# DLRM tower on one core: one more feature taken by one-hot lookup, and Gram buffer, z buffers and packing per tile

## The diff under test

Feature 2 (a table of 1000 rows) is no longer gathered but looked up, as the fifth of set 0: 17 gathers a tile and nine lookups a wide. `ids_wide` has three slots in place of four. `gram` holds one tile in place of two; `z` is two buffers, each [pair half, chunk, sample], and each tile is packed by itself (nine DMAs a tile, of half the width). The small tables at the start land in `gram` (three slots) and in the second half of `embT` (three).

```diff
-SETS = ((12, 22, 19, 20), (8, 17, 26, 24))
+SETS = ((2, 12, 22, 19, 20), (8, 17, 26, 24))
-WIDE_SLOTS = 4
+WIDE_SLOTS = 3
-    SMALL_SLOTS = F * PAIR // (VCHUNKS * P)
+    SMALL_SLOTS = F * P // (VCHUNKS * P)
-        gram = sb("gram", [P, F, PAIR])
-        z = sb("z", [P, CHUNKS, PAIR])
+        gram = sb("gram", [P, F, P])
+        z = [sb(f"z{b}", [P, 2, CHUNKS, P]) for b in range(2)]
         def small(n):
-            return in_gram[:, n % SMALL_SLOTS]
+            at = n % (2 * SMALL_SLOTS)
+            room = (gram[0:VROWS] if at < SMALL_SLOTS else embT[0:VROWS, P:PAIR, :]).rearrange("p a b -> p (a b)")
+            at = at % SMALL_SLOTS * VCHUNKS * P
+            return room[:, at:at + VCHUNKS * P].rearrange("p (c d) -> p c d", c=VCHUNKS)
...
-            def pack(j, moved, at=0, width=PAIR, b=None, first=False):
-                if not first:
-                    sp.wait_ge(h1_done, M1 * j)
-                    if b is not None:
-                        load_bottom(j + 1, b)
-                sp.wait_ge(gram_moved, HALVES * moved)
-                for f, g, row, n in TRIPLES:
-                    sp.dma_start(z[row:row + n, :, at:at + width],
-                                 gram[g:g + n, f:f + CHUNKS, at:at + width]).then_inc(z_packed, 16)
+            def pack(j, p):
+                if j >= 2:
+                    sp.wait_ge(h1_done, M1 * (j - 1))
+                sp.wait_ge(gram_moved, HALVES * (2 * j + p + 1))
+                for f, g, row, n in TRIPLES:
+                    sp.dma_start(z[j % 2][row:row + n, p], gram[g:g + n, f:f + CHUNKS, :]).then_inc(z_packed, 16)
+            for j in range(NPAIR_TILES):
+                pack(j, 0)
+                if 1 <= j < LAST:
+                    sp.wait_ge(h1_done, M1 * j)
+                    load_bottom(j + 1, (j + 1) % 2)
+                if j < LAST:
+                    pack(j, 1)
             pack_last(sp, "sp")
...
             def move_gram(i, p, h, first=False):
-                if p == 0 and h == 0 and not first:
-                    act.wait_ge(z_packed, PACKED * i)
+                if h == 0 and not first:
+                    act.wait_ge(z_packed, PACKED * (2 * i + p))
                 move_gram_half(act, act.copy, gram_moved, i, p, h, range(NQUAD))
...
                 stage_lookup(0, n, True, int(n + WIDE_SLOTS >= NL))
+                if n == FIRST[1] - 1:
+                    act.wait_ge(low_cast, 2 * SMALL_SLOTS)
```

More of the change, by code:

```diff
@@ L122, in tower @@
         bottom = [sb(f"bottom{b}", [P, PAIR]) for b in range(2)]
-        gram = sb("gram", [P, F, PAIR])
-        in_gram = gram[0:VROWS].rearrange("p f s -> p (f s)")[:, 0:SMALL_SLOTS * VCHUNKS * P].rearrange(
-            "p (n c d) -> p n c d", n=SMALL_SLOTS, c=VCHUNKS)
+        gram = sb("gram", [P, F, P])
+        z = [sb(f"z{b}", [P, 2, CHUNKS, P]) for b in range(2)]
         def small(n):
-            return in_gram[:, n % SMALL_SLOTS]
-        z = sb("z", [P, CHUNKS, PAIR])
+            at = n % (2 * SMALL_SLOTS)
+            room = (gram[0:VROWS] if at < SMALL_SLOTS else embT[0:VROWS, P:PAIR, :]).rearrange("p a b -> p (a b)")
+            at = at % SMALL_SLOTS * VCHUNKS * P
+            return room[:, at:at + VCHUNKS * P].rearrange("p (c d) -> p c d", c=VCHUNKS)
         w1 = sb("w1", [P, CHUNKS + 1, H1])
@@ L208, in move_gram_half @@
             for c in quads:
-                s = P * p + (h * NQUAD + c) * PER_QUAD
+                s = (h * NQUAD + c) * PER_QUAD
                 ins = copy(gram[0:F, :, s:s + PER_QUAD],
@@ L223, in pack_last @@
         def pack_last(engine, queue):
-            engine.wait_ge(h1_done, M1 * LAST)
+            engine.wait_ge(h1_done, M1 * (LAST - 1))
             engine.wait_ge(last_moved, 2 * HALVES)
             for f, g, row, n in LAST_PACKS[queue]:
-                engine.dma_start(z[row:row + n, :, P:PAIR], gram[g:g + n, f:f + CHUNKS, P:PAIR]
+                engine.dma_start(z[LAST % 2][row:row + n, 1], gram[g:g + n, f:f + CHUNKS, :]
                                  ).then_inc(last_packed[queue], 16)
@@ L251, in _ @@
                 load_small(sp, SMALL_BY_ACT + n)
-            for n in range(SMALL_BY_ACT + WIDE_SLOTS, SMALL_SLOTS):
+            for n in range(SMALL_BY_ACT + WIDE_SLOTS, 2 * SMALL_SLOTS):
                 load_small(sp, n)
@@ L256, in _ @@
                 load_bottom(b, b)
-            for n in range(SMALL_SLOTS, NL):
-                sp.wait_ge(low_cast, n - SMALL_SLOTS + 1)
+            for n in range(2 * SMALL_SLOTS, NL):
+                sp.wait_ge(low_cast, n - 2 * SMALL_SLOTS + 1)
                 load_small(sp, n)
@@ L381, in look_up_phase, with mlp @@
                         turn(i, 0, m)
-            def mlp(j, b, width=PAIR, at=0, grams_of=None, turn_of=None, first=False, last=False):
+            def mlp(j, b, width=PAIR, tile=None, grams_of=None, turn_of=None, first=False, last=False):
                 if last:
@@ L389, in mlp @@
                 else:
-                    pe.wait_ge(z_packed, PACKED * (j + 1))
+                    pe.wait_ge(z_packed, PACKED * (2 * j + (2 if tile is None else 1)))
                 for m in range(M1):
@@ L396, in mlp @@
                     for k, n in enumerate(chunk_rows):
-                        x = z[0:n, k, at:at + width] if k < CHUNKS else bottom[b][:, at:at + width]
+                        tiles = slice(0, 2) if tile is None else slice(tile, tile + 1)
+                        x = z[b][0:n, tiles, k, :] if k < CHUNKS else bottom[b][:].rearrange(
+                            "d (t s) -> d t s", t=2)[:, tiles, :]
                         mm = pe.matmul(mlp_ps[m % 2][:, 0:width], w1[0:n, k, P * m:P * m + P], x,
@@ L445, in _ @@
             mlp(LAST, 1, P, 0)
-            mlp(LAST + 1, 1, P, P, last=True)
+            mlp(LAST + 1, 1, P, 1, last=True)
         @block.vector
@@ L489, in _ @@
                 build_onehot(0, n, 1, True)
-                if n == NL // 2:
+                if n == 2 * SMALL_SLOTS:
                     place_bottom(0, 0, True)
@@ L524, in _ @@
             turn_of_pair(LAST, 1, stage=False)
+            dve.wait_ge(z_packed, PACKED * (2 * LAST + 1))
             for h in range(HALVES):
@@ L637, in _ @@
             mlp(LAST - 1, PAIR * (LAST - 1), grams_of=LAST)
+            act.wait_ge(z_packed, PACKED * (2 * LAST + 1))
             for h in range(HALVES):
```

## What the kernel has to compute

```python
# 2048 samples; 26 tables of 1000 to 125000 rows x 128, float32; r_bottom_output 2048 x 128
e = jnp.stack([tbl_0[ids[:, 0]], ..., tbl_25[ids[:, 25]]], axis=1)      # 2048 x 26 x 128
all_emb = jnp.concatenate([bottom_output[:, None, :], e], axis=1)       # 27 features
gram = jnp.einsum('bfd,bgd->bfg', all_emb, all_emb)
z = gram[:, triu_i, triu_j]                                             # 351 pairs of each sample
h = jnp.concatenate([z, r_bottom_output], axis=1)
h = jnp.maximum(h @ W_top1 + b_top1, 0.0)                               # 479 -> 512
h = jnp.maximum(h @ W_top2 + b_top2, 0.0)                               # 512 -> 256
y = h @ W_top3                                                          # 256 -> 1
```

## Where the time went without the edit

| | us |
|---|---|
| median of three runs | 395.08 |
| the profiled execution | 397.84 |
| its span | 396.0 |
| PE busy | 321.9 (81%) |
| DVE busy | 229.0 (58%) |
| ACT busy | 149.9 (38%) |
| POOL busy | 279.0 (70%) |

### Profiler output for the unedited kernel

How to read it: one execution, slowest core, us unless ns; L and a number is a source line. 1 busy time by engine, 2 the same in 40 slices (tenths; PEclk the granted TensorE clock), 3 DMA queues, 4 the chain that set the end, 5 groups by cost and what they waited for, 6 DMA issues and landing times.

```text
span 396.0 us, 12415 instructions
## 1 busy us (share of the span) xinstructions
PE 321.9 (81%) x5364; PEld 253.6 (64%) x5364; DVE 229.0 (58%) x373; ACT 149.9 (38%) x280; POOL 279.0 (70%) x299
## 2 busy tenths in 40 slices
PE   0287777399998989699999979699999899449868
PEld 0165555377786768476867658476867677338657
DVE  1699999339368935588197806497297712211310
ACT  2224532345242534261525233261516243705232
POOL 5777777777777777777777777777777777777110
PEclk9999999679999999899999989899999999858998
DMA  5576774425422552226322632226323532232100
GB/s 135 180 185 189 191 201 102 132 53 131 124 68 56 131 126 68 56 61 165 80 66 65 163 85 68 56 63 164 81 66 75 150 83 68 62 89 55 43 21 0
DMA packets 32344, 39.15 MB, mean 99 GB/s; under 512 B 9274, under 2 KB 25313, under 8 KB 32292
## 3 DMA queue, kind: packets, MB, share of 16 engines
q0 software_dynamic: 9312, 18.94, 19.3%
q10 hardware_dynamic: 14038, 9.97, 10.3%
q1 hardware_dynamic: 8942, 9.47, 8.1%
HBM read 35.25 MB, written 0.01 MB: 89 GB/s over the span
## 4 chain that ended last, share of the span: by engine, by line
PE 30%; DVE 24%; POOL 15%; issue 12%; DMA 10%; SPq 7%; ACT 1%; POOLq 0%; DVEq 0%
DVE onehot L462 20%; POOL rows L310 15%; PE gram_ps L366 10%; PE mlp_ps L398 8%; PE looked_ps L340 7%; DMA ids_wide<-ids_looked 4%; DMA z<-gram 4%; SPq L276 3%; PE turned L352 3%; SPq L238 3%; DVE embT L220 3%; DMA rows<-tbl,ids_now 2%; DVE parts L480 1%; ACT gram L210 1%; SPq L228 1%
## 5 line engine op out<-in xcount | busy, mean ns | idle before, releaser
L310 POOL DMA_INDIRECT rows<-tbl,ids_now x288 | 275.1, 955 | 90.7 <-issue 84.2
L462 DVE TENSOR_SCALAR onehot<-ids_wide,row_number 128x513 fp32r<-128x513 int32 x256 | 172.4, 738 | 41.7 <-PE looked_ps L340 30.8
L340 PE MATMUL looked_ps<-onehot,parts 125*128 125x512 f32 x512 | 140.5, 419 | 29.9 <-DVE parts L480 24.3
L340 PEld LDWEIGHTS looked_ps<-onehot,parts 125*128 125x128 f32 x512 | 95.8, 197 | 58.5 <-issue 20.1
L220 DVE COPY embT<-turned 128x512 f32<-128x512 f32 (+2 forms) x84 | 48.4, 587 | 102.7 <-PE turned L352 102.7
L210 ACT COPY gram<-gram_ps 27x432 f32<-27x432 f32 x124 | 63.4, 511 | 78.2 <-PE gram_ps L366 77.1
L366 PE MATMUL gram_ps<-embT 128*27 128x27 f32 x4096 | 55.8, 198 | 26.8 <-issue 14.2
L366 PEld LDWEIGHTS gram_ps<-embT 128*27 128x27 f32 x4096 | 47.0, 108 | 41.7 <-issue 26.6
L352 PE MATMUL turned<-identity,rows 128*128 128x128 f32 x288 | 49.0, 284 | 10.1 <-DMA rows<-tbl,ids_now 8.2
L398 PE MATMUL mlp_ps<-z,w 126*128 126x256 f32 (+1 forms) x216 | 51.8, 379 | 5.2 <-DMA z<-gram 5.2
L352 PEld LDWEIGHTS turned<-identity,rows 128*128 128x128 f32 x288 | 35.9, 144 | 21.2 <-DMA rows<-tbl,ids_now 9.7
(11 more groups left out here) (20 smaller groups left out, 50.6 us busy)
## 6 DMA issues: line engine op xcount, KB each, us to landing
ids_wide<-ids_looked ACTq DMA_DIRECT2D x32, 256.5 KB, 5.2
rows<-tbl,ids_now POOLq DMA_INDIRECT x288
gram<-tbl SPq DMA_DIRECT2D x6, 500.0 KB
ids_wide<-ids_looked SPq DMA_DIRECT2D x4, 256.5 KB, 16.5
bottom<-bottomT SPq DMA_DIRECT2D x8, 128.0 KB, 2.4
gram<-tbl ACTq DMA_DIRECT2D x2, 500.0 KB
z<-gram SPq DMA_DIRECT2D x7, 78.0 KB
w<-W ACTq DMA_DIRECT2D x1, 512.0 KB
```

The source lines that it names most:

```text
L310: pool.indirect_dma_start(rows[p][:, GATHERED.index(f), :], None, tables[f - 1], bass.IndirectOffsetOnAxis(ap=ids_now[:, slot, f - 1:f], a ...
L340: mm = pe.matmul(looked_ps[n % 2][:], parts[0:VROWS, n, part, HALF_CHUNKS * half + c, :], onehot[built(q, n, half) % BUILT][0:VROWS, c, 0: ...
L462: ins = dve.tensor_scalar(onehot[h % BUILT][:, c, :], ids_wide[:, n % WIDE_SLOTS, :, 0:RUN], row_number[:, k:k + 1], None, ALU.is_equal)
```

## A guess before measuring

TensorE and VectorE were taken to set the pace until about 276 us, gathers only behind that. 395 us plus 19 of lag minus 14 won back gave 400 us, between 391 and 408.

## Timing with the edit

Slower: a run takes 6.3% more time than it did.

| | before | after |
|---|---|---|
| median, us | 395.78 (4 runs) | 422.71 (4 runs) |
| ratio, 95% interval | | 1.063 (1.056 to 1.070) |
| profiled execution, its span | 397.84, 396.0 | 423.12, 421.3 |
| PE busy | 321.9 | 338.2 |
| DVE busy | 229.0 | 251.3 |

The kernel became 6.3% slower, about 27 us; 5 us had been forecast. One of the four runs after (425.55 us) fell in a slower state of the chip, so the ratio goes by the other three (median 422.3), the table by all four. First the second part of the page after (span in 40 slices, here of 10.5 us), and under it its fourth part, the chain of work that ended last.

A forecast was written before the change was run, and what follows sets the result against it.

The forecast's parts named there:

- the sum: Whole kernel: 395 us before, plus 19 us of lag, minus 14 us won back at the end, gives 400 us.
- a wait at the start that might even help: At the start, VectorE now waits for ids, so part of the ninth lookup could be absorbed there; no separate size given.
- what TensorE gets back at the end, 14 us: Last two pairs: 9 us of waiting for gathered rows, plus 4 to 5 us of slow clock and other idle time.
- the lag that the ninth lookup makes, 19 us: Before the last two pairs: 6.6 us at the start, 15 over three later wides, less 2 to 3 for sixteen transposes.
- which stream binds: Until about 276 us TensorE and VectorE set the pace; only then does TensorE wait for gathered rows, 8.2 to 9.7 us.
- the packing is no cost: Packing by tile halves what each pack moves, not its nine issues; perhaps 1 us a pair less TensorE waiting, not counted.
- The strongest way to the other side: Middle-phase lookups fill idle time, the start absorbs part, the shorter gather stream shows: 388 us; faster by over 1% had 0.18.

## Afterwards

### Why the prediction was wrong

The measured outcome is 6.3% slower, 422.7 against 395.8 us. It has two causes. The larger is the ninth lookup in place of 16 gathers: it made the kernel as late as forecast but won less back, 16 us in all where 5 had been forecast. The other is the third slot for ids, 11 us, which the forecast had at nothing. Three runs take the outcome apart: the old eight lookups in the new buffers and packing took 395.2 us beside 396.3 of the kernel before (no cost); the ninth lookup in place of 16 gathers then took 411.3 us (16 us); and three slots for ids in place of four took it to 422.7 us (11 us). The slot's price was measured a second time without the ninth lookup: 406.2 against 395.2 us, again 11.

In the forecast's own terms (MLPs are numbered by their pair, from 0): TensorE was to come to the last pairs 19 us late and to win 14 us back there. By the first activation of MLP 4 the changed kernel is 35.5 us late (313.1 against 277.6 us), 14.4 us of it by the third slot; from there to the end it takes 108.2 us in place of 118.4, so 10.2 us were won back. Without the third slot's part the lag is 21.1 us, near the forecast.

1. **The step that failed first: the sum left `WIDE_SLOTS = 3` out.** The forecast priced gathers, builds, matmuls and packs, and named the ids only as a wait at the start that might even help. But the slot count is a distance in time. ScalarE asks for the ids of lookup n + slots once it has staged lookup n. With four slots lookups 0 to 3 of a wide have their ids before their phase begins; with three, lookup 3's ids are asked for inside the phase, behind two Gram moves and a placement of 4.4 us. VectorE's new waits for ids add up to 14.2 us, 8.4 of them before MLP 0, and with a fourth slot alone they are gone and the time falls by 11.4 us. It could have been worked out from the diff and the trace of before: there, between MLP 1 and MLP 2, ScalarE stages lookup 0 at 177.4 us, VectorE starts to build lookup 3 at 179.5 us, and the median load of ids takes 5.2 us to land. An estimate from these three numbers is a wait of some 3 us in each phase of set 0; measured were 2.7 and 2.9 us in the two later ones.

2. **The step that was mis-sized: what TensorE gets back at the end, 14 us.** The forecast took the 9 us of waiting for gathered rows and 4 to 5 us of slow clock and other idle time as time to be won back. From MLP 4's first activation to the end the kernel before takes 118.4 us; the changed kernel takes 108.2 and the one with nine lookups and four slots 111.0, in one profiled execution each. So 10 and 7 us came back; the instructions there are the same in both, and the 3 us between them are not explained. The waits for rows are gone, but not all of the time. These are the waits between MLP 5 and MLP 6 with nine lookups and four slots:

```profile
PEld gram_ps L366 <- issue: 11.0, 10, 3.7
...
PE gram_ps L366 <- issue: 5.8, 4, 2.1
PE gram_ps L366 <- ACT embT L556: 3.5, 1, 3.5
```

Before, the same stretch showed 7.2 us of waiting for rows, 2.9 of "issue" and none for ScalarE; in the changed kernel it shows none for rows, 2.8 of "issue" and 3.0 for ScalarE. So where the rows no longer come late, ScalarE's placement of lookups is what TensorE waits for next. Against the eight lookups in the same new layout (112.6 us) 1.6 and 4.4 us came back.

3. **Right in its sum, and partly by luck: the lag that the ninth lookup makes, 19 us.** With four slots MLP 4 begins 21.1 us later than before, and 19.4 us later than with eight lookups in the same layout. The forecast 6.6 us at the start and 5 us for each later wide were to give 11.6 us by MLP 0 and 10 more by MLP 4, less some transposes. Measured against the eight lookups: 10.8 by MLP 0, then 9.5 in the phase before MLP 2 and none in the one before MLP 4. The sum was right, the even spread was not, and two errors in it cancel. Before MLP 4 the kernel of eight lookups runs on a granted clock of 0.90, the one of nine on 1.00. From each trace, that stretch (us, busy PE, PEld, DVE, ACT, POOL, clock, DMA share, GB/s), first of eight lookups:

```profile
230.00:279.00 49.00, 41.53 (x665) 32.81 (x664) 27.77 (x47) 17.34 (x31) 37.12 (x40) 0.90 0.33 87
```

and of nine with four slots:

```profile
249.00:298.00 49.00, 42.48 (x679) 32.85 (x678) 32.81 (x55) 18.50 (x32) 37.11 (x40) 1.00 0.36 93
```

VectorE has 5 us more to do in the same 49 us, and TensorE 14 matmuls more, at a clock of 1.00. That the clock is what paid for them was not tested.

4. **Right: which stream binds.** GpSimd's 16 gathers fewer, 20 us of its stream, bought little. Its time went into waiting for TensorE to transpose: 3.4 us before, 42.5 after, and it left the chain of waits, where it had 15%. (That share is no price: with eight lookups in the new layout it was 36%, in a kernel as fast as before.) The phase of set 0 is bound by VectorE's builds, closely followed by TensorE. With 6 of the 8 builds of one lookup left out in wides 1 to 3 (12.1 us of VectorE) the kernel with four slots took 405.3 in place of 411.3 us; with 12 of its 16 matmuls left out (9.6 us of TensorE) 408.4 us, which isn't clear of the noise.

5. **Right: the packing is no cost.** With eight lookups and four slots the new buffers, and nine DMAs a tile instead of a pair, took 0.997 of the time before.

6. **The strongest way to the other side fell.** It had the middle phases fill idle time and the start absorb part of the ninth lookup. At the start VectorE is busy without a gap: with nine lookups and four slots 41.0 of 41 us between 36 and 77. A single Gram buffer does stop ScalarE for 8.0 us at the first pack, but with four slots and its order turned, so that this wait went, MLP 0 began only 0.3 us earlier (117.86 to 117.56). With three slots the same wait stands ahead of the request for ids that VectorE then waits 4.6 us for; what it costs there was not measured.

### What to carry to other kernels

A number of buffers is a lead time. When a diff shrinks a ring "to make room", write down for each slot who asks for its refill, behind what other work of that queue, and when the reader needs it; here one slot out of four, 2 KB a partition, cost 11 us. And time that an engine waits for the slowest stream is not all there to be won back: before it is counted, look for what stands ready to be the next wait in that stretch; here 7 to 10 us came of the 14 counted on. Work moved off a saturated queue pays only if the engines that take it on have room: here 20 us of gathers went, and the 10 us of new work a wide, for two engines that were already busy, made the kernel some 19 us late before the saving showed.

### What the runs showed of the hardware

- A 256 KB broadcast load of ids takes 4 to 5 us from issue to landing on ScalarE's queue (median 4.1 us after, 5.2 before). The first ones, on SyncE's queue at the start, between loads of the small tables, take 16.4 us.
- The granted clock fell in phases where TensorE stood idle for a few microseconds: its mean was 0.88 between MLP 1 and MLP 2 after the change, 0.94 with nine lookups and four slots, 0.96 with eight in the new layout. Its two levels show in the matmuls there: eight lookup matmuls take 2.12 us at the full clock of 2.4 GHz. The 32 behind the idle time that ends at 208.4 us took 10.32 us in place of 8.5; up to about 214 us they ran at a granted clock of 0.50, the lower level of 1.2 GHz. The Trainium skill, "TensorE: Matmul & The Clock Gate", section "HAM oscillation — how this bites in real kernels", tells of waits for DMA that send the clock down again and again, and counts the slow work behind each as a cost of its own. The trace agrees on the fall of the clock behind 3.06 us of idle time, but not on a cost here: the last eight matmuls had to wait for VectorE's builds until 216.9 us anyway.
